# Splitting the experts' weights inside the expert stage, from four raw buffers, and issuing each batch's scatters in three runs

## The chip, the cores and the metric

The kernel runs on one core of a Trainium2 chip (trn2). The metric is the device time of one execution in microseconds; before the change three runs gave 1361.01, 1365.84 and 1365.84, a median of 1365.84. Engines are named as in the profile: PE (TensorE matmuls), PEld (its weight loads), DVE (VectorE), ACT (ScalarE), POOL (GpSimd), SP (SyncE, which here only issues DMAs).

## The reference

The input x is 8 batches of 1024 tokens of 256 numbers, 8192 tokens in all. Each row is normalised (layer norm) and goes two ways, and the results are added:

- Linear attention with 16 heads: Q, K and V from three 256 x 256 products; the norms of Q and K are divided out; 64 random features a head with relu; one sum over the tokens for K times V; a quotient for each token; an output product.
- A mixture of 8 experts: a router picks each token's best two experts, with the two softmax weights scaled to sum 1. An expert takes its tokens in order up to a capacity of 2561 and computes silu(x w1) w2 with a hidden width of 1024.

```
xn  = layernorm(x)
x   = x + attention(xn) + (moe(xn) + xn)
h   = silu(einsum('ech,ehf->ecf', buf, w1))     # buf: each expert's tokens
out = einsum('ecf,efh->ech', h, w2)             # then each token's two rows, weighted and added
```

All arithmetic is to hold float32 accuracy. The kernel gets it from float16 by splitting each operand into a high and a low half and running three passes (high x high, high x low, low x high).

## The kernel before, in words

There are two stages. The **attention stage** takes the 8 batches one after the other, in turns; each turn ends batch b's attention while it prepares batch b + 1. `pe_turn`, `act_turn`, `dve_turn`, `pool_turn` and `sp_turn` write out each engine's order by hand, and semaphores tie them together. The **expert stage** walks 71 tiles of sorted token rows, 64 of 256 rows and 7 of 128. For each tile, `hidden` (L991) runs the first product on PE, ACT applies silu (L669), DVE splits the result (L1553, L1555), `expert_out` (L1007) runs the second product one tile later, ACT scales it (L679), and POOL adds the rows into the output with an indirect DMA (L1184). POOL also loads each tile's row numbers (L1169) and gathers its rows three tiles ahead (L1177); SP transposes the gathered rows by DMA into the tile's input (`rows_turn`, L465).

The steps that the change touches, in a turn b, with batch b's attention half done when its second group of four attention products (`attend`, L863) ends:

- DVE divides (`normalise`, L1402 to L1405), places the tokens in the experts' lists (`place`, L1341 to L1359; its end releases POOL), takes the low halves of Q and K of batch b + 1 (`qk_halves`, L1282), then `norms` (L1288 on), `out_drain` (L1423), `v_over_norm` (L1309 to L1311) and `row_sums` (L1240). Between them stand four `w_low` (L1274).
- POOL issues 16 indirect DMAs that write the tokens' records into the table in DRAM (`scatter`, L1100), then refines the square roots of the second half's norms (`norm_refine`, L1088 to L1093, released by DVE's guess at L1219) and sums V (L1066 to L1070). `v_over_norm` of the second half waits for the refined norms, and PE's `kv_sum` (L832) of the second half waits for `v_over_norm`.
- PE runs `qk_project` (L743) of batch b + 1 for each half, `o_project` (L889) of batch b, `square_sums` (L777), `k_features` (L804), `kv_sum` (L832) and `q_features` (L849).
- The experts' weights are split on the way: in turn b the four parts of expert b (512 KB each: two of w1, two of w2) are loaded into one of two raw buffers (`w_load`, L409), ACT takes the high half (`w_high`, L531), DVE the low half (`w_low`, L1274), both into one of two staging buffers, and SP stores them (`w_store`, L414) into a DRAM tensor `wsplit`. When the attention stage is over, SP loads each expert's split weights (2 MB) into the SBUF area `we` (L517), which overlaps most of the attention stage's buffers. Expert 0's part of `we` overlaps nothing, and it is loaded before the last turn.

After the last turn SP runs this, and `rows_turn` of tile t stands behind the load of expert t + 1:

```
if e == 1:
    sp_turn(sp, B - 1, "tail")
    ... wait for the stores of wsplit, the last outputs and the table ...
if e > 0:
    sp.wait_ge(experts_in, 16 * e)
sp.dma_start(we[:, e * EXPERT:(e + 1) * EXPERT], wsplit[e]...).then_inc(experts_in, 16)
if e > 0:
    rows_turn(sp, e - 1)
```

Of the kernel before, what the change touches and what calls it, by code (L numbers as in the profile page):

```python
# [155 lines left out]
def moe_attention(nc, x, Wq, bq, Wk, bk, Wv, bv, Wo, bo, proj_t, router_t, w1, w2, out):  # L156
# [4 lines left out]
    meta = nc.dram_tensor("slot_table", [META_ROWS, 2], I32, kind="Internal").ap()  # L161
    wsplit = nc.dram_tensor("experts_split", [E, P, 4, 2, 1024], F16, kind="Internal").ap()

    with ExitStack() as ctx:
        def sb(name, shape, dt):
            return ctx.enter_context(nc.sbuf_tensor(name, shape, dt))
# [33 lines left out]

        AREA = 16384 + 166528 + 3072
        EXPERT = 4 * 2 * 1024
        area = sb("area", [P, AREA // 4], F32)
        cursor = [EXPERT // 2]

# [47 lines left out]
        bo_hl = osb[0][0:1, 1, :].bitcast(F16).rearrange("p (h n) -> p h n", h=2)  # L253
        w_raw = [view([1024], F32) for _ in range(2)]
        w_st = [view([2, 1024], F16) for _ in range(2)]
        bn = view([NT, 6], F32)
# [39 lines left out]
        hT = [view([FF // P, 2, TS], F16) for _ in range(2)]  # L296
        y_sb = [view([2, D], F32) for _ in range(2)]


# [46 lines left out]
        out_stored = [sem(f"out_stored{i}") for i in range(2)]  # L346
        w_in = [sem(f"w_in{i}") for i in range(2)]
        w_hi, w_lo = sem("w_hi"), sem("w_lo")
        w_out = [sem(f"w_out{i}") for i in range(2)]
        dve_prep, dve_attn, dve_table = sem("dve_prep"), sem("dve_attn"), sem("dve_table")  # L350
        tab_found = sem("tab_found")
        experts_in = sem("experts_in")
        meta_in = sem("meta_in")
# [42 lines left out]
        w2_rows = w2.rearrange("e f d -> (e f) d")  # L396
        ws_rows = wsplit.rearrange("e p c h n -> (e p) c (h n)")

        def w_load(sp, e, c):

            if c < 2:
                src = w1_rows[bass.ds(e * D + c * P, P), :]
                dst = w_raw[c % 2]
            else:
                src = w2_rows[bass.ds(e * FF + (c - 2) * 4 * P, 4 * P), :].rearrange("(c p) d -> p c d", p=P)
                dst = w_raw[c % 2].rearrange("p (c d) -> p c d", c=4)
# [4 lines left out]
        def w_store(sp, e, c):  # L411
            dst = ws_rows[bass.ds(e * P, P), c, :]
            hold(sp, w_lo, e * 4 + c + 1)
            sp.dma_start(dst, w_st[c % 2].rearrange("p h n -> p (h n)")).then_inc(w_out[c % 2], 16)  # L414

# [52 lines left out]
        def _(sp):  # L468
# [33 lines left out]

            for n in range(2):
                sp.wait_ge(w_out[n], 16 * 2 * (E - 1))
            for e in range(E):
                if e == 1:
                    sp_turn(sp, B - 1, "tail")
                    for n in range(2):
                        sp.wait_ge(w_out[n], 16 * 2 * E)
                    wait_read(sp, "attn", "out3", B - 1)  # L510
                    for n in range(2):
                        sp.wait_ge(out_stored[n], 16 * 2 * B)
                    sp.wait_ge(meta_stored, 16 * TOPK * NT * B)
                    wait_read(sp, "attn", "tab", B - 1)
                if e > 0:
                    sp.wait_ge(experts_in, 16 * e)
                sp.dma_start(we[:, e * EXPERT:(e + 1) * EXPERT],  # L517
                             wsplit[e].rearrange("p c h n -> p (c h n)")).then_inc(experts_in, 16)
                if e > 0:
                    rows_turn(sp, e - 1)  # L520
            sp.wait_ge(experts_in, 16 * E)
            for t in range(E - 1, MT):
                rows_turn(sp, t)


        def w_high(act, e, c, first=False):

            hold(act, w_in[c % 2], (e * 2 + c // 2 + 1) * 16)
            if not (first and c < 2):
                hold(act, w_out[c % 2], (e * 2 + c // 2) * 16)  # L530
            nc.scalar.activation(w_st[c % 2][:, 0, :], w_raw[c % 2], ACT.Copy, scale=R_SCALE).then_inc(w_hi, 1)  # L531

# [73 lines left out]

        def act_turn(act, b, phase, first=False):
            body = phase == "body"
# [35 lines left out]
            if body:  # L644
                resid_rows(act, b + 1, 0)
                qk_read_half(act, b + 1, 1, 0, 4)
                w_high(act, b, 2)
                squares_copy(act, phase, b + 1, 1)
            oT_copy(act, phase, b, 1)
            if not body:  # L650
                w_high(act, b, 2)
# [4 lines left out]
            w_high(act, b, 3)  # L656
            k_relu(act, b + 1, 0)
# [25 lines left out]
        def _(act):  # L683
# [22 lines left out]
            k_relu(act, 0, 1)  # L706
            act_turn(act, 0, "body", first=True)
            for b in range(1, B - 1):
# [4 lines left out]
            for n in range(2):  # L713
                act.wait_ge(out_stored[n], 16 * 2 * B)
                act.wait_ge(w_out[n], 16 * 2 * E)
# [378 lines left out]

        def scatter(pool, b):

            pool.wait_ge(slots_ready, b + 1)
            for n in range(TOPK * NT):
                k, t = n // NT, n % NT
                nc.gpsimd.indirect_dma_start(meta, bass.IndirectOffsetOnAxis(slot_i[:, k, t:t + 1], 0),  # L1100
                                             rec[:, k, t, :], None).then_inc(meta_stored, 16)

        def pool_turn(pool, b, phase):
            if phase == "tail":
                scatter(pool, b)
                return
            for half in range(2):
                x_low(pool, b + 1, half)
            scatter(pool, b)
            norm_refine(pool, b + 1, 1)  # L1110
            v_total(pool, b + 1)
# [159 lines left out]
        def w_low(dve, e, c):  # L1271

            dve.wait_ge(w_hi, e * 4 + c + 1)
            v.scalar_tensor_tensor(w_st[c % 2][:, 1, :], w_raw[c % 2], R_SCALE, w_st[c % 2][:, 0, :],  # L1274
                                   ALU.mult, ALU.subtract).then_inc(w_lo, 1)
# [150 lines left out]
        def dve_turn(dve, b, phase, first=False):  # L1426
# [41 lines left out]
            if body:  # L1468
# [90 lines left out]
        def _(dve):  # L1559
# [60 lines left out]
            def group(g, last=False):  # L1620
                for u in range(LASTG if last else GRP):
                    t = g * GRP + u
                    hidden_split(dve, t, u)

            for n in range(2):
                dve.wait_ge(out_stored[n], 16 * 2 * B)
                dve.wait_ge(w_out[n], 16 * 2 * E)
            for g in range(NG - 1):
# [28 lines left out]
```

## Time and profile before

| | |
|---|---|
| median of 3 runs | 1365.84 us (1361.01 to 1365.84) |
| profiled execution | 1363.75 us, its span 1362.1 us, mean granted clock 0.934 |
| busy in the span | PE 86%, DVE 61%, POOL 51%, ACT 45% |
| attention stage, prologue and eight turns | 0 to about 606 us |
| first expert product | 623.3 us |
| expert stage | 623.3 us to the end |
| chain that ended last | PE 64%, DVE 16%, POOL 7%, "issue" 7%, ACT 4%, DMA 1% |

The span runs from the first to the last instruction; the time of the execution is 1.65 us more. The profile's page cuts the span into 40 slices: DVE is at 60 to 90% in the slices of the attention stage, PE at 40 to 80%; from the 19th slice on PE is at 90% or more and DVE at 40%. "issue" is time in which an engine waited for nothing that the profile shows.

### The profile page before, as it was taken

What the parts mean: (1) busy time and instruction counts of PE and PEld (TensorE: products, weight loads), DVE (VectorE), ACT (ScalarE), POOL (GpSimd) and SP (SyncE); (2) the same over time, 40 slices, a digit from 0 to 9 for tenths busy, and PEclk for the clock granted to TensorE, in tenths of its full rate; (3) what the DMA queues carried; (4) which work ended last, traced back from release to release, by engine and by line L of the source; (5) the groups of instructions that cost most, each with busy time, mean ns of one, the idle gap of its engine ahead of it and who ended that gap; (6) DMA issues with size and microseconds to landing.
All of it is one profiled execution on the core that took longest, in us unless ns stands there. A gap on an engine that the chain in (4) does not pass through costs nothing.

```text
span 1362.1 us, 37786 instructions
## 1 busy us (share of the span) xinstructions
PE 1170.9 (86%) x14168; PEld 941.9 (69%) x14168; DVE 827.8 (61%) x1953; ACT 619.0 (45%) x1101; POOL 696.3 (51%) x646
## 2 busy tenths in 40 slices
PE   4678777878787868546999999999999999999986
PEld 2445455646464646335888888888888888888875
DVE  6789888999889987853444444444444444444432
ACT  4567676777686868232322333233323332333221
POOL 3317281818182827351465555555555555555442
PEclk9889798989798979667999999999999999999999
DMA  4116051515141414149854444445444444444440
GB/s 145 54 33 187 33 186 33 187 34 181 39 161 60 156 33 144 76 148 290 245 89 77 79 75 77 78 75 78 74 77 78 74 77 78 75 78 76 68 56 10
DMA packets 150984, 131.84 MB, mean 97 GB/s; under 512 B 88897, under 2 KB 139330, under 8 KB 149794
## 3 DMA queue, kind: packets, MB, share of 16 engines
q1 hardware_dynamic: 118530, 94.66, 24.3%
q0 software_dynamic: 32288, 34.78, 15.9%
q8 instruction: 127, 2.08, 0.7%
q14 instruction: 39, 0.32, 0.1%
HBM read 60.90 MB, written 51.69 MB: 83 GB/s over the span
## 4 chain that ended last, share of the span: by engine, by line
PE 64%; DVE 16%; POOL 7%; issue 7%; ACT 4%; DMA 1%; SPq 0%; DVEq 0%; ACTq 0%; POOLq 0%
PE bank L1007 26%; PE bank L991 26%; POOL slot_table L1100 4%; DVE area L1380 4%; PE bank L863 3%; PE bank L832 2%; PE bank L849 2%; PE bank L804 2%; PE bank L743 1%; DVE area L1282 1%; PE bank L889 1%; PE bank L768 1%; DVE area L1405 1%; ACT area L558 1%; DVE area L1371 1%
## 5 line engine op out<-in xcount | busy, mean ns | idle before, releaser
L991 PE MATMUL bank<-area 128*128 128x256 f16 (+1 forms) x3408 | 375.8, 269 | 22.4 <-DMA area<-xg 17.9
L1553 DVE TENSOR_SCALAR area<-area 128x512 f16<-128x512 f32 (+1 forms) x284 | 125.2, 441 | 417.7 <-ACT area L669 404.1
L1007 PE MATMUL bank<-area 128*128 x3240 | 365.6, 273 | 5.2 <-DVE area L1555 5.0
L991 PEld LDWEIGHTS bank<-area 128*128 x3408 | 323.6, 98 | 65.3 <-issue 24.8
L1007 PEld LDWEIGHTS bank<-area 128*128 128x128 f16 x3240 | 315.5, 98 | 44.3 <-issue 7.0
L1184 POOL DMA_INDIRECT out_dram<-area,mt x135 | 218.5, 1618 | 221.9 <-ACT area L679 192.8
L1100 POOL DMA_INDIRECT slot_table<-area x128 | 147.2, 1150 | 213.6 <-DVE dump_f L1359 173.4
L669 ACT ACTIVATE area<-bank 128x512 f32<-128x512 f32 (+1 forms) x284 | 163.5, 576 | 186.8 <-PE bank L991 185.6
L679 ACT ACTIVATE area<-bank,mt 128x256 f32<-128x256 f32 x135 | 57.0, 470 | 320.0 <-PE bank L1007 320.0
L1555 DVE SCALAR_TENSOR_TENSOR area<-area 128x512 f16<-128x512 f32 (+1 forms) x284 | 189.5, 667 | 9.8
L1177 POOL DMA_INDIRECT xg<-xn_split,mt x135 | 135.6, 1004 | 43.8 <-issue 40.5
L558 ACT ACTIVATE area<-bank 128x512 f16<-128x512 f32 x128 | 67.0, 602 | 74.9 <-PE bank L863 47.4
L1169 POOL DMA_DIRECT2D mt<-slot_table x71 | 52.7, 742 | 93.7 <-issue 93.7
L743 PE MATMUL bank<-area,w_hl 128*128 128x512 f16 x384 | 90.7, 395 | 1.3 <-ACT area L576 1.3
L1380 DVE SCALAR_TENSOR_TENSOR area<-bank,area 128x512 f16<-128x512 f32 x128 | 79.7, 683 | 11.7 <-ACT area L558 10.5
L863 PEld LDWEIGHTS bank<-area 128*128 128x128 f16 x1536 | 44.9, 105 | 46.3 <-issue 32.9
L863 PE MATMUL bank<-area 128*128 128x34 f16 x1536 | 47.0, 190 | 32.2 <-issue 18.8
L743 PEld LDWEIGHTS bank<-area,w_hl 128*128 128x128 f16 x384 | 37.8, 101 | 47.2 <-issue 8.9
L1061 POOL TENSOR_TENSOR area<-area 128x1024 f16<-128x1024 f32 x16 | 34.9, 2182 | 55.8 <-ACT area L570 55.8
L849 PE MATMUL bank<-area,p_hl 32*128 32x512 f16 x384 | 46.9, 471 | 17.6 <-DVE area L1380 14.8
L804 PE MATMUL bank<-p_hl,area 32*128 32x128 f16 x1536 | 48.6, 226 | 7.7 <-issue 7.7
L768 PE MATMUL bank<-w_hl,area 128*128 128x264 f16 x384 | 50.0, 277 | 5.9 <-ACT area L605 5.9
(190 smaller groups left out, 1353.0 us busy)
## 6 DMA issues: line engine op xcount, KB each, us to landing
area<-in_w_dram SPq DMA_DIRECT2D x32, 512.0 KB
experts_split<-area SPq DMA_DIRECT2D x32, 512.0 KB
area<-experts_split SPq DMA_DIRECT2D x8, 2048.0 KB, 8.0
area<-in_x_dram SPq DMA_DIRECT2D x16, 512.0 KB, 7.4
xn_split<-area SPq DMA_DIRECT2D x16, 512.0 KB, 2.9
out_dram<-area SPq DMA_DIRECT2D x32, 256.0 KB, 5.2
xg<-xn_split,mt POOLq DMA_INDIRECT x135, 2.9
area<-xg SPq DMA_TRANSPOSE x135
```

The costliest lines, as they stand in the source:

```text
L558: nc.scalar.activation(rq[:, p_, 0, :], big[n % BIG_BANKS][:, :], ACT.Relu).then_inc(feat_relu, 1)
L669: nc.scalar.activation(h32[j].rearrange("p a b -> p (a b)")[:, 0:n], big[j][:, 0:n], ACT.Silu, scale=1.0 / R_SCALE).then_inc(mh_silu, 1)
L743: mm = nc.tensor.matmul(big[n][:, :], w_hl[:, wl, k, c0:c0 + P], xT[half][:, xl * KC + k, :], start=(i == 0 and k == 0), stop=(i == 2 and ...
L863: mm = nc.tensor.matmul(dst[:, p_ * KVW:(p_ + 1) * KVW], rq[:, p_, rl, tl * P:(tl + 1) * P], kv_hl[:, kl, p_, :], start=(i == 0), stop=(i ...
L991: mm = nc.tensor.matmul(big[j][:, i2 * n:(i2 + 1) * n], we[:, bass.ds(e * EXPERT + (k * 2048 + wl * 1024 + c * P), P)], moe_xT[t % XT][:, ...
L1007: mm = nc.tensor.matmul(yb[:, a * D:(a + 1) * D], hT[u % 2][:, c, hl, a * P:(a + 1) * P], we[:, bass.ds(e * EXPERT + off, D)], start=(c == ...
L1100: nc.gpsimd.indirect_dma_start(meta, bass.IndirectOffsetOnAxis(slot_i[:, k, t:t + 1], 0), rec[:, k, t, :], None).then_inc(meta_stored, 16)
L1177: nc.gpsimd.indirect_dma_start(xg[:, t % XR, a, :], None, xs, bass.IndirectOffsetOnAxis(mt[:, u % GRP, a, 0:1], 0)).then_inc(rows_in[t % X ...
L1184: nc.gpsimd.indirect_dma_start(orows, bass.IndirectOffsetOnAxis(mt[:, u % GRP, a, 0:1], 0), y_sb[u % 2][:, a, :], None, bounds_check=last_ ...
L1380: v.scalar_tensor_tensor(rq[:, p_, 1, :], big[n % BIG_BANKS][:, :], 0.0, rq[:, p_, 0, :], ALU.max, ALU.subtract).then_inc(qf_split, 1)
L1553: v.tensor_scalar(hi, h, H_SCALE, None, ALU.mult).then_inc(mh_step, 1)
L1555: v.scalar_tensor_tensor(lo, h, H_SCALE, hi, ALU.mult, ALU.subtract).then_inc(mh_split, 1)
```

## The change

The DRAM tensor `wsplit` with its stores, the loads of `we` and the staging buffers go. ACT and DVE write the two halves straight into `we`, for expert 0 in turns 0 to 3 (one part a turn) and for experts 1 to 7 in the expert stage (one part after each of tiles 0 to 27). There are four raw buffers; two of them are kept apart from the area that the stages share, the other two lie at its end and are used in the expert stage alone. PE's wait for an expert's weights is now a wait for DVE's count of low halves. After the last turn SP goes straight to `rows_turn`, with one `w_load` behind each of the turns of tiles 1 to 26. ACT and DVE wait for the last stores of outputs and of normalised rows before the expert stage, where they waited for the stores of `wsplit`. POOL's 16 scatters of a turn, except in the last turn, wait before the 6th for the first `qk_project` of the next batch's second half, and before the 11th for the second output product of the batch's first half.

```diff
-    wsplit = nc.dram_tensor("experts_split", [E, P, 4, 2, 1024], F16, kind="Internal").ap()
...
         def w_load(sp, e, c):
+            raw = w_raw[c % 2 if e == 0 else c]
...
-            if c >= 2:
+            if e == 0 and c >= 2 or e == 1 and c < 2:
                 hold(sp, w_lo, e * 4 + c - 1)
-            sp.dma_start(dst, src).then_inc(w_in[c % 2], 16)
...
+            elif e > 1:
+                hold(sp, w_lo, e * 4 + c - 3)
+            sp.dma_start(dst, src).then_inc(w_in[c % 2 if e == 0 else c], 16)
...
         def sp_turn(sp, b, phase, x_next=True):
-            w_store(sp, b, 0)
-            w_load(sp, b, 2)
-            w_store(sp, b, 1)
-            w_load(sp, b, 3)
             out_store(sp, b, 0)
             out_store(sp, b, 1)
-            w_store(sp, b, 2)
-            if body:
-                w_load(sp, b + 1, 0)
-            w_store(sp, b, 3)
-            if body:
-                w_load(sp, b + 1, 1)
             out_store(sp, b, 2)
             out_store(sp, b, 3)
+            if b < 4:
+                w_load(sp, (b + 2) // 4, (b + 2) % 4)
...
+            sp_turn(sp, B - 1, "tail")
+            for t in range(MT):
                 rows_turn(sp, t)
+                if 1 <= t < 4 * (E - 1) - 1:
+                    w_load(sp, (t + 1) // 4 + 1, (t + 1) % 4)
...
         def act_turn(act, b, phase):
-            w_high(act, b, 0, first)
-            w_high(act, b, 1, first)
...
-                w_high(act, b, 2)
...
-            w_high(act, b, 3)
+            if b < 4:
+                w_high(act, 0, b)
...
             def group(g, first=False, last=False):      # ACT, expert stage
                     silu(act, g * GRP + u, u, first and u == 0)
+                    if g * GRP + u < 4 * (E - 1):
+                        w_high(act, (g * GRP + u) // 4 + 1, u % 4)
...
         def hidden(pe, t, u, first):
-            hold(pe, experts_in, e * 16 + 16)
+            hold(pe, w_lo, e * 4 + 4)
...
+        def scatter(pool, b, phase):
             for n in range(TOPK * NT):
+                if phase == "body" and n == 5:
+                    pool.wait_ge(qk_filled, (b + 1) * QK_USES + 5)
+                if phase == "body" and n == 10:
+                    pool.wait_ge(attn_filled, nth("attn", "out1", b))
...
         def dve_turn(dve, b, phase, first=False):
-            w_low(dve, b, 0)
-            w_low(dve, b, 1)
...
-            w_low(dve, b, 2)
             out_drain(dve, phase, b, 1, first)
-            w_low(dve, b, 3)
+            if b < 4:
+                w_low(dve, 0, b)
...
                     hidden_split(dve, t, u)             # DVE, expert stage
+                    if t < 4 * (E - 1):
+                        w_low(dve, t // 4 + 1, t % 4)
```

## Rows read from the trace of the kernel before

**Rows 1.** Busy time by stretch: PE, PEld, DVE, ACT, POOL, then PEclk, DMA share, GB/s.
```profile
299.10:368.30 69.20, 54.66 (x940) 37.80 (x939) 62.06 (x167) 49.52 (x85) 35.61 (x35) 0.89 0.35 109
...
700.00:800.00 100.00, 100.00 (x919) 89.47 (x917) 45.53 (x80) 30.83 (x57) 58.02 (x49) 1.00 0.46 78
```
**Rows 2.** Chain of waits around the end of attention: start us, us, what.
```profile
604.74 1.35 DVE area L1423 x2
...
623.30 7.19 PE bank L991 x48
...
683.90 2.91 issue
```
**Rows 3.** POOL, SP in order of time: start us, us, engine, line; [idle before <-releaser].
```profile
604.61 1.07 POOL L1177 DMA_INDIRECT xg<-xn_split,mt  x1 [0.30 <-issue]
...
656.21 1.65 POOL L1184 DMA_INDIRECT out_dram<-area,mt  x1 [0.30 <-issue]
...
669.39 1.66 POOL L1184 DMA_INDIRECT out_dram<-area,mt  x1 [0.30 <-issue]
...
614.43 3.23 SPq L465 DMA_TRANSPOSE area<-xg  x2
...
681.58 38.17 SPq L465 DMA_TRANSPOSE area<-xg  x10
```
**Rows 4.** Page, DMA issues: count, median us from issue to landing.
```profile
xg<-xn_split,mt POOLq DMA_INDIRECT x135, 2.9
```
**Rows 5.** POOL in order of time, turn 3: fifth and eleventh scatter, then the refinement.
```profile
311.41 2.01 POOL L1100 DMA_INDIRECT slot_table<-area  x1 [0.31 <-issue]
...
320.31 0.96 POOL L1100 DMA_INDIRECT slot_table<-area  x1 [0.30 <-issue]
...
328.20 0.80 POOL L1088 TENSOR_TENSOR area<-area 128x128 f32<-128x128 f32 x1
...
330.54 1.32 POOL L1088 TENSOR_TENSOR area<-area 128x128 f32<-128x128 f32 x1
...
333.43 0.47 POOL L1088 TENSOR_TENSOR area<-area 128x128 f32<-128x128 f32 x1
```
**Rows 6.** DVE in order of time, turn 3.
```profile
310.24 2.35 DVE L1274 SCALAR_TENSOR_TENSOR area<-area 128x1024 f16<-128x1024 f32 x2
...
327.32 0.23 DVE L1219 TENSOR_SCALAR area<-area 128x128 int32<-128x128 int32 x1
...
330.22 1.32 DVE L1274 SCALAR_TENSOR_TENSOR area<-area 128x1024 f16<-128x1024 f32 x1
...
336.63 0.55 DVE L1309 RECIPROCAL area<-area 128x64 f32<-128x64 f32 x1 [1.69 <-POOL area L1093]
```
**Rows 7.** DVE in order of time, turn 4.
```profile
389.85 0.75 DVE L1282 SCALAR_TENSOR_TENSOR area<-bank,bqk_w,area 128x512 f16<-128x512 f32 x1 [0.41 <-ACT area L540]
```
**Rows 8.** PE in order of time, turn 3, then turns 1 and 6.
```profile
309.67 5.34 PE L743 MATMUL bank<-area,w_hl 128*128 128x512 f16 x24
...
316.99 1.49 PE L889 MATMUL bank<-wo_hl,area 128*128 128x256 f16 x12
...
203.87 0.40 PE L804 MATMUL bank<-p_hl,area 32*128 32x128 f16 x4 [3.65 <-issue]
...
552.53 1.92 PE L832 MATMUL bank<-xg,area 128*32 128x64 f32 x58 [2.71 <-issue]
```
**Rows 9.** Busy time by stretch, the start of turn 1's hole; columns as in rows 1.
```profile
198.00:201.00 3.00, 2.22 (x110) 2.00 (x109) 2.17 (x3) 2.17 (x4) 2.91 (x3) 1.00 1.04 373
```
**Rows 10.** POOL, DVE, ACT in order of time, a steady expert tile; last, ACT's w_high.
```profile
918.84 1.66 POOL L1184 DMA_INDIRECT out_dram<-area,mt  x1 [2.63 <-ACT area L679]
...
919.65 0.55 DVE L1553 TENSOR_SCALAR area<-area 128x512 f16<-128x512 f32 x1 [5.39 <-ACT area L669]
...
917.72 0.84 ACT L679 ACTIVATE area<-bank,mt 128x256 f32<-128x256 f32 x2 [4.64 <-PE bank L1007]
...
602.50 2.02 ACT L531 ACTIVATE area<-area 128x1024 f16<-128x1024 f32 x2
```

More of the change, by code:

```diff
@@ L199, in moe_attention @@
         xg = sb("xg", [P, XR, 2, 2 * D], F16)
-        AREA = 16384 + 166528 + 3072
+        AREA = 177792
         EXPERT = 4 * 2 * 1024
         area = sb("area", [P, AREA // 4], F32)
+        w_raw = [sb(f"w_raw{i}", [P, 1024], F32)[:, :] for i in range(2)]
         cursor = [EXPERT // 2]
@@ L253, in moe_attention @@
         bo_hl = osb[0][0:1, 1, :].bitcast(F16).rearrange("p (h n) -> p h n", h=2)
-        w_raw = [view([1024], F32) for _ in range(2)]
-        w_st = [view([2, 1024], F16) for _ in range(2)]
         bn = view([NT, 6], F32)
@@ L297, in moe_attention @@
         y_sb = [view([2, D], F32) for _ in range(2)]
+        cursor[0] = (AREA - 8192) // 4
+        w_raw += [view([1024], F32) for _ in range(2)]
         weights_loaded = sem("weights_loaded")
@@ L346, in moe_attention @@
         out_stored = [sem(f"out_stored{i}") for i in range(2)]
-        w_in = [sem(f"w_in{i}") for i in range(2)]
+        w_in = [sem(f"w_in{i}") for i in range(4)]
         w_hi, w_lo = sem("w_hi"), sem("w_lo")
-        w_out = [sem(f"w_out{i}") for i in range(2)]
         dve_prep, dve_attn, dve_table = sem("dve_prep"), sem("dve_attn"), sem("dve_table")
         tab_found = sem("tab_found")
-        experts_in = sem("experts_in")
         meta_in = sem("meta_in")
@@ L396, in moe_attention @@
         w2_rows = w2.rearrange("e f d -> (e f) d")
-        ws_rows = wsplit.rearrange("e p c h n -> (e p) c (h n)")
+        we_parts = we.rearrange("p (e c h n) -> p e c h n", e=E, c=4, h=2)
         def w_load(sp, e, c):
+            raw = w_raw[c % 2 if e == 0 else c]
             if c < 2:
                 src = w1_rows[bass.ds(e * D + c * P, P), :]
-                dst = w_raw[c % 2]
+                dst = raw
             else:
                 src = w2_rows[bass.ds(e * FF + (c - 2) * 4 * P, 4 * P), :].rearrange("(c p) d -> p c d", p=P)
-                dst = w_raw[c % 2].rearrange("p (c d) -> p c d", c=4)
-            if c >= 2:
+                dst = raw.rearrange("p (c d) -> p c d", c=4)
+            if e == 0 and c >= 2 or e == 1 and c < 2:
                 hold(sp, w_lo, e * 4 + c - 1)
-            sp.dma_start(dst, src).then_inc(w_in[c % 2], 16)
[L411 to L414, printed above, removed]
+            elif e > 1:
+                hold(sp, w_lo, e * 4 + c - 3)
+            sp.dma_start(dst, src).then_inc(w_in[c % 2 if e == 0 else c], 16)
         def x_load(sp, b, half):
@@ L500, in _, with w_high @@
             sp_turn(sp, B - 2, "body", x_next=False)
[L503 to L522, printed above, removed]
-                rows_turn(sp, t)
[L526 to L531, printed above, removed]
+            sp_turn(sp, B - 1, "tail")
+            for t in range(MT):
+                rows_turn(sp, t)
+                if 1 <= t < 4 * (E - 1) - 1:
+                    w_load(sp, (t + 1) // 4 + 1, (t + 1) % 4)
+        def w_high(act, e, c):
+            raw = c % 2 if e == 0 else c
+            hold(act, w_in[raw], (c // 2 + 1 if e == 0 else e + 2 if c < 2 else e) * 16)
+            nc.scalar.activation(we_parts[:, e, c, 0, :], w_raw[raw], ACT.Copy, scale=R_SCALE).then_inc(w_hi, 1)
         def qk_read_half(act, b, half, n0=0, n1=4):
@@ L605, in oT_copy, with act_turn @@
                 nc.scalar.copy(oT[:, 2 * j:2 * j + 2], src).then_inc(attn_taken, 1)
-        def act_turn(act, b, phase, first=False):
+        def act_turn(act, b, phase):
             body = phase == "body"
@@ L650, in act_turn @@
             if not body:
-                w_high(act, b, 2)
-                w_high(act, b, 3)
                 return
@@ L655, in act_turn @@
             v_copy(act, phase, b + 1, HT + 1)
-            w_high(act, b, 3)
+            if b < 4:
+                w_high(act, 0, b)
             k_relu(act, b + 1, 0)
@@ L706, in _ @@
             k_relu(act, 0, 1)
-            act_turn(act, 0, "body", first=True)
+            act_turn(act, 0, "body")
             for b in range(1, B - 1):
@@ L714, in _ @@
                 act.wait_ge(out_stored[n], 16 * 2 * B)
-                act.wait_ge(w_out[n], 16 * 2 * E)
+                act.wait_ge(xs_stored[n], 16 * B)
             def group(g, first=False, last=False):
@@ L1093, in norm_refine @@
             g.tensor_scalar(norm[:, half], nu, 1e-8 * W_SCALE, None, ALU.add).then_inc(norm_ready, 1)
-        def scatter(pool, b):
+        def scatter(pool, b, phase):
             pool.wait_ge(slots_ready, b + 1)
@@ L1104, in pool_turn @@
             if phase == "tail":
-                scatter(pool, b)
+                scatter(pool, b, phase)
                 return
@@ L1108, in pool_turn @@
                 x_low(pool, b + 1, half)
-            scatter(pool, b)
+            scatter(pool, b, phase)
             norm_refine(pool, b + 1, 1)
```

4 lines of the change are left out of this document (2 added, 2 removed).

## The prediction, made before the changed kernel was run

> **What bounds the kernel now.** I read the busy time by stretch first, then the chain of waits turn by turn, then each engine's order of time where the chain changes hands, and last the rows of the steady tiles.
>
> The two stages have different bounds. In the expert stage PE has no hole: 100 of 100 us [rows 1], and 919 matmuls there at 96 a tile make 9.6 tiles, 10.45 us each. Nothing in that stretch is won by taking work off DVE or ACT. In a turn of attention (69.2 us) DVE is busy for 62.1, PE for 54.7 [rows 1]; the chain goes from engine to engine, and two paths run side by side to the same point, `kv_sum` and `q_features`:
>
> - POOL's: `place` ends, 16 scatters, refinement, `v_over_norm` of the second half, the next `choose`. In turns 2, 4, 5 and 6 the chain runs through the refinement.
> - PE's: `out_drain` of the first half, `square_sums`, `k_features`, `kv_sum`. In turns 0, 1 and 3 the chain runs here, and it has holes: in seven turns 13 pauses in the midst of a row of matmuls, put down to "issue", 2.4 to 4.8 us a turn, 23.9 in all; the longest are the two of [rows 8]. They fall into the stretches where all DMA engines are busy (share 1.04, 373 GB/s at the hole of turn 1 [rows 9]).
>
> Between the stages PE stands still: the last output is drained at 604.74 + 1.35 = 606.1, the first expert product starts at 623.3 [rows 2].
>
> **The change, part by part.** The sum is made against the profiled execution, 1363.75 us (span 1362.1 and 1.65 around it); it lies 2.1 under the median of the three runs.
>
> *The turn between the stages.* SP no longer waits for the landing of the last outputs and of the last split weights, and `rows_turn(0)` no longer stands behind a 2 MB load. What is late next: the drain's end at 606.1 with the last store's issue, or the second gather of tile 0, issued at 604.61 and landing 2.9 later, 607.5 [rows 3, 4]. I take 607.5. From the issue of a tile's transposes to its first product it was 683.90 + 2.91 - 681.58 = 5.2 us for tile 6, when most expert loads were done [rows 2, 3]. So PE starts at 612.7 instead of 623.3: 10.6 us. Ends: transposes as slow as tile 0's were, 623.3 - 614.4 = 8.9 [rows 2, 3], 6.9 us won; gather not last, 606.5 + 5.2, 11.6 won. ACT and DVE still wait for the last stores, but need their data only after the first quarter of a tile.
>
> *Early tiles.* PE waits once, 2.91 us at 683.9 [rows 2], for tile 6's rows: POOL's adds come 13.2 us apart (656.21, 669.39 [rows 3]) while PE's tiles take 10.45. With no 2 MB loads in flight I count the wait as gone: 2.9, at least 0.
>
> *The splits taken out of the turns.* (1) The pair of `w_low` at 310.24 (2.35 us) stands on DVE's path, but what follows, the low halves of Q and K, then waits for ACT: in turn 4 DVE stood 0.41 before the last of them [rows 6, 7], since ACT follows PE's `qk_project`. I take 0 for the pair itself; at most 0.45 a turn. (2) POOL: the fifth scatter takes 2.01 where others take 0.96, and it overlaps that pair; the refinement's products take 0.80 and 1.32 where an undisturbed one takes 0.47, beside the third and the fourth `w_low` [rows 5, 6]. That is 1.05 + 0.33 + 0.85. But the refinement also needs DVE's guess, which ended at 327.55 while POOL was ready at 328.2 [rows 5, 6]: only 0.65 of the 1.05 counts. Turns 0 to 3 keep one split (expert 0's part) where the fourth stood, so the 0.85 stays there. POOL's path wins 1.0 in turns 0 to 3 and 1.8 in turns 4 to 6. (3) The DMA burst in the middle of a turn: two stores and two loads of 512 KB, two outputs of 256 KB, two halves of x, 3.5 MB; 2.0 are left in turns 0 to 3, 1.5 in turns 4 and 5, 0.5 in turn 6, where expert 0's load of 2 MB goes too. The holes should shrink with it. No row shows a turn without the burst, so from both sides: none goes (0), all go (23.9). I take a third in turns 0, 1 and 3 (1.0, 1.5, 1.1) and half in turns 4 and 5; the value is nearer to none, because x and the outputs still come at the same place. With a third of the holes kept out, turn by turn, the later of the two paths gives 1.0, 1.5, 1.0, 1.1, 1.8, 1.8; turn 6, where the second hole (2.71 [rows 8]) follows `kv_sum` of the late half, 3.0. Sum 11.2.
>
> On these holes, the Trainium skill (Runtime: NRT & Kernel Launch, Instruction fetch mechanics) says that each engine's sequencer fetches its own instructions by DMA ahead of need, at a cost mostly hidden. If that held here, the holes would be no fetch and would stay, as in the rival where only the turn pays.
>
> *Splits added to the expert stage.* 28 `w_high` of about 1.0 on ACT and 28 `w_low` of 1.2 to 1.3 on DVE [rows 6, 10], one a tile. ACT stood 4.64 idle before scaling, DVE 5.39 before the next tile's split [rows 10]: both hide them with 3.6 and 4.1 left, cost 0. If that cover went, each further microsecond would be paid 28 times. Behind ACT's wait for a load stand the scaling and the next silu, so PE; but the load is issued some four tiles ahead. Behind SP's wait in `w_load` (a raw buffer's last reader, three tiles back) stand the next transposes, which wait longer for their gather anyway. PE's wait for an expert's parts passes: expert e is finished after 4e tiles, and an expert has about eight.
>
> *The scatters' waits.* Behind them stand the other scatters, the refinement and V's sum, hence `v_over_norm` and PE. In turn 3 the first product of the second half is done a quarter into 309.67 + 5.34, at 311.0; the fifth scatter, without its disturbance, ends at 312.4. The second output product ends at 318.5; the eleventh scatter started at 320.31, and would start at 319.3 [rows 5, 8]. Both waits pass, cost 0, with 1.4 and 0.8 of cover. Where it is gone, a late microsecond moves the refinement by one, up to seven times.
>
> Sum: 10.6 + 2.9 + 11.2 = 24.7; 1363.75 - 24.7 = 1339.1. Medians lay 0 to 2 us above the profiled execution: **1340**.
>
> **Rivals.**
>
> - *Only the turn pays* (1347). The holes stay, PE's path holds the turns, and the POOL path's gain shows only where that path led by itself: about 3. For it: the holes also come in turn 6, without x's load. Against it: each lies in a stretch of full DMA. 1363.75 - 10.6 - 2.9 - 3 = 1347.
> - *All holes go* (1331). Then the POOL path limits: about 1.8 a turn with what slack there is, 5 in turn 6, 17 in all, and the turn pays 11.6: 1363.75 - 11.6 - 2.9 - 17 = 1332, less if the 0.45 of DVE comes too. Against it: 1.5 to 2 MB remain.
> - *The waits bind* (1357). If PE's products come a microsecond after POOL would have gone on, each of seven turns loses its POOL gain and one more: 1363.75 - 13.5 + 7. Against it: 0.8 and 1.4 of cover.
> - *The expert stage is starved* (1415, slower). 28 loads of 512 KB now run beside gathers, transposes and adds. POOL's adds wait for the one before; the 2 MB loads made their period 13.2 instead of 10.45 [rows 1, 3]. POOL has 2.63 a tile to spare [rows 10]; from there on every microsecond is PE's. At the full price 28 x 2.7 = 76. Against it: a quarter of the bytes per tile, and the DMA engines are busy for 0.46 there [rows 1]. The Trainium skill (DMA: Bandwidth & Descriptors, Issuing engines are not separate DMA queues) speaks for it: whichever engine issues them, all transfers share 16 engines and interleave.
>
> **How the numbers follow.** Forecast 0.52, only the turn 0.22, all holes 0.13, waits 0.07, starved 0.06. The forecast's own range is 1333 to 1346. The range reaches to the ends of the unknown costs: 1363.75 - 6.9 - 0 - 3 = 1354 above; below, all holes with some of DVE's 0.45 a turn, 1328. That leaves out the starved case and half of the waits'. Half a percent, 6.8 us, is about what a measurement of this kernel tells from none: faster by more (under 1359) holds for the first three and half of the fourth, 0.90; within, 0.03; slower, 0.07.
>
> **What would show it.** First expert product 6 to 8 us after the last drain's end (17 now), with the transposes right behind the gather; no wait of PE in tiles 1 to 10; tiles still 10.45 apart. In the turns: a fifth scatter near 1.0, PE's holes shorter by a third or more, turns of 67 to 68 us. The forecast is wrong if the turns keep 69, if the holes vanish, if scatters pause before the sixth or eleventh, or if PE waits for rows or for DVE in tiles 0 to 27.

## The result and the profile after

The changed kernel takes **1336.97 us** (median of ten runs, 1334.85 to 1340.39) against 1366.23 of the kernel before (1361.01 to 1374.93): a ratio of 0.978, 95% interval 0.9761 to 0.98. Forecast were 1340 and a range of 1328 to 1354. The profiled execution after took 1338.41 us, its span 1336.8; it is set against the profiled one of before, 1363.75. Line numbers have shifted: `hidden` is now L960, `kv_sum` L801, `k_features` L773, `scatter` L1073, `out_drain` L1396, `w_low` L1247, `w_high` L502.

The busy time by stretch, turn 3 and the 100 us of [rows 1] (columns as there):

```profile
297.60:366.49 68.89, 54.77 (x940) 36.91 (x939) 59.27 (x164) 46.60 (x82) 34.01 (x35) 0.87 0.18 56
700.00:800.00 100.00, 100.00 (x919) 89.63 (x917) 53.02 (x84) 39.01 (x66) 56.15 (x48) 1.00 0.56 124
```

The expert stage has taken the splits in: PE is still busy for 100 of 100 us and makes the same 919 matmuls, while DVE went from 45.5 to 53.0, ACT from 30.8 to 39.0, the DMA share from 0.46 to 0.56. In turn 3 the DMA share halved (0.35 to 0.18) and DVE lost 2.8 us of work, but the turn is 0.31 us shorter and no more.

Between the stages, DVE, POOL, SP and PE in order of time (columns as in [rows 3]):

```profile
594.49 0.69 DVE L1396 SCALAR_TENSOR_TENSOR area<-bank,area 128x512 f32<-128x512 f32 x1 [1.04 <-PE bank L858]
...
592.89 0.97 POOL L1150 DMA_INDIRECT xg<-xn_split,mt  x1 [0.30 <-issue]
...
596.10 5.42 SPq L453 DMA_TRANSPOSE area<-xg  x4
...
602.03 3.38 PE L960 MATMUL bank<-area 128*128 128x256 f16 x15 [7.58 <-DMA area<-xg]
```

The last drain ends at 595.18, the second gather is issued at 592.89 and its landing, 3.2 later, releases the transposes at 596.10; the first product follows 5.9 later. In [rows 2, 3] the transposes started 8.3 after the drain and the product 8.9 after them.

I cut both spans at the same four points: the end of the last attention product of the prologue, the same of the last turn, the first expert product, the end.

| stretch, us | before | after | won | forecast |
|---|---|---|---|---|
| start to the first turn | 91.10 | 93.17 | -2.07 | 0 |
| the seven turns | 493.93 | 480.95 | 12.98 | 11.2 |
| to the first expert product | 38.27 | 27.91 | 10.36 | 10.6 |
| expert stage | 738.80 | 734.77 | 4.03 | 2.9 |

The first row is chance: over the profiles of this study that point lies anywhere from 91.1 to 93.6 us, without regard to what a kernel changes. The turns themselves repeat: in this kernel and in four below that leave them alone, or drop only the scatters' waits, the seven sum to 480.1 to 481.1. By the medians 29.3 us were won and between the two profiled executions 25.3, since that of before lies 2.5 under its median and that of after 1.4 above.

### The profile page after: what moved, and what is told of

It reads as the page before. It is cut to its first block, busy times and chain, and to the rows that moved or that the text cites. A ratio compares the mean times of both kernels' runs of the same rounds, so it can differ in the third digit from the quotient of the medians.

```text
span 1336.8 us, 37711 instructions
## 1 busy us (share of the span) xinstructions
PE 1173.6 (88%) x14168; PEld 943.7 (71%) x14168; DVE 830.8 (62%) x1953; ACT 619.6 (46%) x1101; POOL 683.2 (51%) x646
## 3 DMA queue, kind: packets, MB, share of 16 engines
q8 instruction: 127, 2.08, 0.7%
## 4 chain that ended last, share of the span: by engine, by line
PE 53%; issue 1%; POOL 1%; DMA 1%; DVE 1%; ACT 0%; POOLq 0%; SPq 0%
PE bank L960 26%; PE bank L976 26%; POOL slot_table L1073 1%; DVE area L1526 0%; DMA area<-xg 0%; DVE area L1524 0%; DMA xg<-xn_split,mt 0%; ACT area L636 0%; DMA out_dram<-area,mt 0%; DMA mt<-slot_table 0%; POOLq L1140 0%; POOL out_dram L1157 0%; SPq L453 0%; ACT area L646 0%; POOL xg L1150 0%
## 5 line engine op out<-in xcount | busy, mean ns | idle before, releaser
L960 PE MATMUL bank<-area 128*128 128x256 f16 (+1 forms) x3408 | 375.8, 268 | 8.5 <-DMA area<-xg 7.6
L960 PEld LDWEIGHTS bank<-area 128*128 x3408 | 324.3, 98 | 50.5 <-issue 10.4
L1073 POOL DMA_INDIRECT slot_table<-area x128 | 140.3, 1096 | 212.1 <-DVE dump_f L1332 171.4
L712 PEld LDWEIGHTS bank<-area,w_hl 128*128 128x128 f16 x384 | 38.2, 102 | 47.9 <-issue 10.2
L509 ACT ACTIVATE area<-bank,bqk_w 128x512 f32<-128x512 f32 x64 | 44.5, 695 | 31.2 <-PE bank L712 30.9
L1255 DVE SCALAR_TENSOR_TENSOR area<-bank,bqk_w,area 128x512 f16<-128x512 f32 x64 | 46.4, 747 | 19.2 <-ACT area L511 19.2
```

The lines of the kernel that those rows point to most:

```text
L712: mm = nc.tensor.matmul(big[n][:, :], w_hl[:, wl, k, c0:c0 + P], xT[half][:, xl * KC + k, :], start=(i == 0 and k == 0), stop=(i == 2 and ...
L960: mm = nc.tensor.matmul(big[j][:, i2 * n:(i2 + 1) * n], we[:, bass.ds(e * EXPERT + (k * 2048 + wl * 1024 + c * P), P)], moe_xT[t % XT][:, ...
```

## The experiments

**What holds the turns.** By turn, 0 to 6, the gains are 1.5, 1.4, 0.7, 0.3, 1.6, 2.4, 5.1; forecast were 1.0, 1.5, 1.0, 1.1, 1.8, 1.8, 3.0. In turns 1 and 3 the long pauses are still there, 3.67 and 3.36. PE in order of time after the change, turn 1, where [rows 8] has 3.65:

```profile
202.90 0.29 PE L773 MATMUL bank<-p_hl,area 32*128 32x128 f16 x4 [3.67 <-issue]
```

x's load is issued at 194.84 and its burst ends near 201. So my first theory was that the pauses follow x's load.

```diff
         def sp_turn(sp, b, phase, x_next=True):
-            if body and x_next:
-                x_load(sp, b + 2, 0)
-                x_load(sp, b + 2, 1)
             if body:
                 xs_store(sp, b + 1, 0)
                 xs_store(sp, b + 1, 1)
+            if body and x_next:
+                hold(sp, qk_filled, (b + 1) * QK_USES + 1)
+                x_load(sp, b + 2, 0)
+                x_load(sp, b + 2, 1)
```

> The kernel after, with SP's two loads of x for batch b+2 moved behind the two stores of xs and held until TensorE has made the first product of batch b+1's projection, so that no load of x runs while the features and the attention products are being issued. Theory (the TensorE holes of 1.4 to 3.7 us that are left in turns 0 to 4 follow x's load, since each ends about 2 us after the load's burst and turns 5 and 6, with no load at that place, have nearly none): the holes of turns 0 to 4 fall below 0.7 us each, about 10 us in sum, less what the moved load delays elsewhere; turns 0 to 4 go from 67.6 to 68.9 us to about 66 to 67, and the kernel from 1337 to 1327 to 1333. Rival (the holes belong to a place in the program, whatever is loaded there): they stay at their places and the time stays within 1335 to 1340.

Measured: 1337.6 us (1335.8 to 1337.78), ratio 0.9778 [0.9751, 0.9805]; the turns sum to 481.6. As the rival had it, nothing is won, and yet the pauses are not what they were. PE in turn 1 of this kernel (here `kv_sum` is L802, `k_features` L774), and the DMA view, 199 to 202 and 202 to 204 us:

```profile
199.53 0.28 PE L774 MATMUL bank<-p_hl,area 32*128 32x128 f16 x4 [0.68 <-issue]
201.19 1.10 PE L802 MATMUL bank<-area 128*32 128x64 f32 x64 [1.38 <-DVE area L1285]
202.08 1.09 PE L802 MATMUL bank<-xg,area 128*32 128x64 f32 x60
204.89 0.30 PE L802 MATMUL bank<-xg,area 128*32 128x64 f32 x4 [1.72 <-issue]
```
```profile
DMA packets 0, 0.00 MB, mean 0 GB/s; under 512 B 0, under 2 KB 0, under 8 KB 0
...
DMA packets 1, 0.02 MB, mean 8 GB/s; under 512 B 0, under 2 KB 0, under 8 KB 0
...
q8 instruction: 1, 0.02, 4.2%
```

One long pause became three short ones of nearly the same sum (3.78 and 3.67), with two causes. The first and the third are fetches of PE's own instructions. The only packet between 202 and 204 us is one of the queue "instruction", and PE goes on after it. They also stand at fixed places in the program: the first, as the 3.67 us of the kernel after, four products before a row of 48 ends; the third four before a row of 64 ends. From the one to the other PE issues 4 + 64 + 60 = 128 products, with their weight loads 256 instructions; the profile's page counts 127 packets with 2.08 MB on that queue, 16.4 KB each. The same holds for every pause of the features and sums: counted among all of PE's instructions on record, the sequencer's included, the 13 of before, the 10 of after and the 8 of this kernel all stand 193 to 195 past a multiple of 256. Where PE is that far past N times 256, N packets have landed, and it goes on 1.1 to 1.6 us after the last of them. So PE runs dry at the end of a packet. In the kernel after, the same packet stood behind x's load: it starts with no instruction left to issue before that place, here with 151 left (median of all 127 packets in both kernels 234, at most 288). Its DMA view, 193 to 200 and 200 to 202 us:

```profile
DMA packets 1764, 1.76 MB, mean 251 GB/s; under 512 B 48, under 2 KB 1764, under 8 KB 1764
...
q1 hardware_dynamic: 1764, 1.76, 74.9%
```
```profile
q1 hardware_dynamic: 92, 0.08, 12.3%
q8 instruction: 1, 0.02, 3.1%
```

Seven microseconds of data (x's 1 MB and a 512 KB part of expert 0's weights) without an instruction packet, then the packet, then PE at 202.90. The second pause of the moved load's kernel is a wait for DVE's normed values of V (L1285), which the long fetch had covered: in the kernel after that step ended at 201.23, inside the pause.

**What gave the turns their 13 us.** The splits had taken both engine work and DMA traffic out of the turns; I put each back alone.

```diff
+        def d_high(act, b, c): ...  # 128x1024 copy from a fixed block into w_raw[2..3]
+        def d_low(dve, b, c): ...   # the difference to it, same place
...                                  # at the places of the removed w_high and w_low
```

> The kernel after, with the splits' engine work put back into attention turns 0 to 6 and none of the traffic: three pairs a turn in turns 0 to 3 and four in 4 to 6 (a 128x1024 copy on ACT and a 128x1024 difference on DVE, into buffers that nothing reads). Theory A (the 13 us won in the attention turns came from taking this work off ACT and DVE): the turns go back to 69 to 70 us, turn 6 to 77, the kernel to about 1347 to 1350. Theory B (they came from taking the traffic away): turns within 0.3 us of the kernel after's, the kernel at 1335 to 1340.

Measured: 1346.18 us (1343.61 to 1351.17), 0.9857 [0.9821, 0.9893]; turns 487.96.

```diff
+        def d_store(sp, b, c): ...  # 512 KB, SBUF to DRAM
+        def d_load(sp, b, c): ...   # 512 KB, w1 into w_raw[2..3]
...                                  # at the places of the removed w_store and w_load
```

> The kernel after, with the splits' traffic put back into attention turns 0 to 6 and none of the engine work: four 512 KB stores and three or four 512 KB loads a turn on SP's queue, at the places that they had, with what they wait for. Theory A (the 13 us won in the attention turns came from the work on ACT and DVE): turns within 0.3 us of the kernel after's, the kernel at 1335 to 1340. Theory B (they came from the traffic, by TensorE's holes beside it): the turns go back to 69 to 70 us, turn 6 to 77, the kernel to about 1347 to 1350.

Measured: three of five runs at 1339.6, 1345.32 and 1347.28 us, ratio 0.9818 [0.9773, 0.9862]; the other two took 1363.71 and 3007.86, the last of which nothing here explains. The profiled execution, that of 1363.71, had a granted clock of 0.95 in the expert stage where the kernel after had 1.00, so only the turns are read from it: 488.57. In them its clock was 0.85 against 0.87.

Neither theory holds alone: the work gives back 7.0 of the 13.0, the traffic 7.6. Of these 7.6, PE's waits of 0.2 us and more make up 5.7; the other 1.9 may be the lower clock. They do it in the same part of the turn by different waits. PE in order of time, the work put back (turn 3, `kv_sum` L827), then the traffic put back (turn 1, `k_features` L804):

```profile
340.93 1.22 PE L827 MATMUL bank<-area 128*32 128x64 f32 x64 [3.33 <-DVE area L1317]
```
```profile
202.96 0.40 PE L804 MATMUL bank<-p_hl,area 32*128 32x128 f16 x4 [4.50 <-issue]
```

Summed over the seven turns, from PE's rows with idle time of 0.2 us and more:

| us | turns | pauses "issue" in features and sums | waits for V's normed values | waits for the copy of K times V |
|---|---|---|---|---|
| before | 493.9 | 23.9 | 0.4 | 1.2 |
| after | 481.0 | 14.3 | 0.9 | 0.9 |
| x's load moved | 481.6 | 8.0 | 4.9 | 6.2 |
| work back | 488.0 | 8.7 | 10.7 | 2.5 |
| traffic back | 488.6 | 23.9 | 0 | 0.7 |

The traffic alone makes the pauses of the kernel before; the work alone makes PE wait for DVE's values. In the kernel before, the long pauses covered that wait; 0.4 in the column of V's values agrees with it. That they cover each other shows in the kernels with the same turns, too: in the four mentioned above the pauses come to 11.7 to 14.1 and the waits for V to 1.1 to 3.9, while the three columns together stay at 15.5 to 16.5 (16.1 in the kernel after). The three columns together account for 9.4 of the 13.0 us between before and after, for 5.8 of the 7.0 of the work and for 8.5 where the traffic gave back 7.6, so other waits shrank there. Between before and after, 1.6 more stands at `square_sums` (11.7 and 10.2 us of waits for `out_drain`) and 2.9 at waits of `kv_sum` for ACT's relu of the features (3.5 and 0.7, not brought back by the work, 0.3, or the traffic, 0.7); smaller ones go the other way.

**The waits of the scatters.**

```diff
-                if phase == "body" and n == 5:
-                    pool.wait_ge(qk_filled, (b + 1) * QK_USES + 5)
-                if phase == "body" and n == 10:
-                    pool.wait_ge(attn_filled, nth("attn", "out1", b))
```

> The kernel after without GpSimd's two waits for TensorE's progress among each batch's scatters. Theory (the waits cost nothing and win nothing, since the queue stands at them for 0.3 us, as between any two scatters): the same, 1335 to 1340, turns within 0.3 us. Rival 1 (the waits win: scatters held off let TensorE's instructions or x's load through): holes grow by 0.5 us or more a turn, 1341 to 1345. Rival 2 (the waits bind, the refinement and the resid rows come late): turns shorten by 0.5 us, about 1333.

Measured: 1336.81 us (1335.57 to 1337.57), 0.9778 [0.9746, 0.981], turns 480.1: no effect. In the kernel after, POOL's scatters of turn 3 show why (the fifth, the tenth and the eleventh):

```profile
309.90 0.95 POOL L1073 DMA_INDIRECT slot_table<-area  x1 [0.30 <-issue]
...
316.49 0.96 POOL L1073 DMA_INDIRECT slot_table<-area  x1 [0.31 <-issue]
317.75 0.96 POOL L1073 DMA_INDIRECT slot_table<-area  x1 [0.30 <-PE bank L858]
```

The eleventh was released by PE, but after 0.30 us, the gap that stands between any two; in the seven turns only the eleventh of turn 6 came later, after 0.66. The fifth takes 0.95 where [rows 5] had 2.01.

**The turn between the stages.** First the landing waits ahead of the first transpose, then with a 2 MB load behind them.

```diff
             sp_turn(sp, B - 1, "tail")
+            wait_read(sp, "attn", "out3", B - 1)
+            for n in range(2):
+                sp.wait_ge(out_stored[n], 16 * 2 * B)
+            sp.wait_ge(meta_stored, 16 * TOPK * NT * B)
+            wait_read(sp, "attn", "tab", B - 1)
+            sp.dma_start(...expert 7's region..., ...2 MB of w1...)   # second run only
             for t in range(MT):
```

> The kernel after with the first of the removed steps put back ahead of the expert stage: SP waits, before its first transpose, for all eight batches' outputs to have landed, for the scatters to have landed and for the slot counts to be read. Theory (the 10.4 us won between the last attend product and the first expert product came in part from these waits, which stood last, since the last output store lands after the first gather): the stretch grows from 27.9 us to 30.4 to 32.8 and the kernel by 2.5 to 4.9, to 1339.5 to 1342. Rival (they ran beside GpSimd's scatters, table loads and gather, which set the stretch alone): it stays 27.9 us and the kernel at 1335 to 1340.

Measured: 1339.58 us (1338.6 to 1340.81), 0.9796 [0.9752, 0.984], 2.6 more than the kernel after by medians, with intervals that overlap. In the profile the stretch is 29.1 us against 27.9: 1.2, less than the theory's 2.5. In the eight kernels of this study that leave the stretch as the change made it, it takes 26.3 to 28.9, so 1.2 is hardly told from nothing. The transposes start at 596.62 with attention ended at 572.30, 2.3 later than without the waits, but the product then follows in 4.8 instead of 5.9.

> As the run with the landing waits, with a load of 2 MB (4 x 512 KB of the experts' weights, into the region of expert 7, split over again later) put in SP's queue between those waits and the first transpose. Theory (the transposes then stand behind 2 MB that moves at some 370 GB/s): 3 to 6 us on top of the landing waits, the stretch 34 to 38 us as in the kernel before (38.3), the kernel 1343 to 1347. Rival (the load lies beside the gather and the transposes and costs nothing): the stretch is that of the run with the landing waits.

Measured: 1344.87 us (1342.46 to 1345.04), 0.9832 [0.9788, 0.9876]; the stretch 34.6, 5.5 more. SP's rows, and PE's first product at 606.08:

```profile
595.45 0.38 SPq L498 DMA_DIRECT2D area<-in_w_dram  x1
595.87 8.57 SPq L454 DMA_TRANSPOSE area<-xg  x4
```

From these transposes to the product it is 10.2 us, 4.3 more than in the kernel after, while the 2 MB move beside them (334 GB/s and a DMA share of 1.14 between 600 and 606 us). Of the 10.4 won, the load is 5.5, clear of that spread, and the landing waits 1.2. The rest, 3.7, wasn't put back by a run; two of SP's rows of before bear on it:

```profile
604.85 2.75 SPq L414 DMA_DIRECT2D experts_split<-area  x2
607.64 2.46 SPq L434 DMA_DIRECT2D out_dram<-area  x2
```

SP issued the last outputs' stores there until 610.10, 4.0 after the drain, because `w_store` stood ahead of them, and after the change until 595.58, 0.4 after it.

**The splits in the expert stage.**

```diff
+            if 0 < e < E - 1:       # ACT; the same on DVE ahead of w_low
+                nc.scalar.activation(we_parts[:, E - 1, c, 0, :], w_raw[raw], ACT.Copy, scale=R_SCALE)
             nc.scalar.activation(we_parts[:, e, c, 0, :], ...).then_inc(w_hi, 1)
```

> The kernel after with the splits of the experts 1 to 6 in the expert stage done twice (24 more 128x1024 copies on ACT and 24 more differences on VectorE, into expert 7's region, which is written over later). Theory (they lie beside TensorE with room of 3.6 us on ACT and 4.1 us on VectorE in a tile of some 10.5 us): the same, 1335 to 1340. Rival (the room is taken already): each of the 24 tiles 1 to 2 us longer, 1360 or more.

Measured: 1336.66 us (1335.67 to 1337.56), 0.9787 [0.9752, 0.9821], the expert stage 734.9 against 734.8: free, even done twice. In order of time, ACT's scaling and DVE's next split in a tile of the kernel after, then in this one:

```profile
703.65 0.84 ACT L646 ACTIVATE area<-bank,mt 128x256 f32<-128x256 f32 x2 [3.70 <-PE bank L976]
705.59 0.56 DVE L1524 TENSOR_SCALAR area<-area 128x512 f16<-128x512 f32 x1 [4.26 <-ACT area L636]
```
```profile
702.99 0.84 ACT L648 ACTIVATE area<-bank,mt 128x256 f32<-128x256 f32 x2 [2.75 <-PE bank L978]
704.93 0.56 DVE L1529 TENSOR_SCALAR area<-area 128x512 f16<-128x512 f32 x1 [2.30 <-ACT area L638]
```

The room on ACT and DVE was 4.64 and 5.39 before [rows 10], 3.70 and 4.26 after, and 2.75 and 2.30 when doubled.

**Can the two floors be taken away together?** DVE's chain shortened, without and with x's load moved:

```diff
+                norms(dve, phase, b + 1, 1)
                 if b + 2 < B:
                     row_sums(dve, b + 2)
-                norms(dve, phase, b + 1, 1)
             out_drain(dve, phase, b, 1, first)
-            if b < 4:
-                w_low(dve, 0, b)
             if body:
                 ...
                 v_over_norm(dve, b + 1, 1, chp)
+            if b < 4:
+                w_low(dve, 0, b)
...
-            ch.step(v.tensor_copy(dst[:, :, :, HD:HD + 1], rnf))
+            ch.step(v.tensor_tensor(dst[:, :, :, HD:HD + 1], rnf, rnf, ALU.max))
```

> The kernel after, with VectorE's chain to the second half of the normed values shortened: the guess of the norms ahead of the row sums of batch b+2 (1.2 us earlier), the difference of the split moved behind the normed values (0.85 us of a stall in GpSimd's refinement in turns 0 to 3), and the 1.72 us copy, which stands beside a GpSimd sum, done as a maximum of two same inputs (0.3 us). Theory (in turns 1 and 3 TensorE's holes have two causes of nearly the same size at the same place: the fetch of its instructions behind x's load, and this chain of VectorE; the fetch ends last here): 1 to 2 us faster in all, from turns 0, 2 and 5, 1335 to 1337; turns 1 and 3 keep a hole of 3 us. Rival (VectorE's chain is the cause, and the fetch only lies there): holes below 1 us in turns 0 to 5, 6 to 9 us faster, 1328 to 1331.

> Both: VectorE's chain shortened as in the run before, and x's load moved behind the stores of xs as in the first run. Theory (two causes at one place, each covering the other): with both gone TensorE's holes of 1.4 to 3.7 us in turns 0 to 4 fall to the instruction fetches that nothing hinders, 0.7 to 1.9 us a turn; turns of about 66 to 67.5 us, 5 to 8 us faster than the kernel after, 1329 to 1332, where x's load moved alone won nothing. Rival (the holes are neither): the same as the run with VectorE's chain alone.

Measured: 1340.09 us (1339.1 to 1341.8), 0.9798 [0.9764, 0.9831], and 1340.22 (1335.93 to 1341.22), 0.9794 [0.9759, 0.9829]. Both theories miss: the turns sum to 483.2 and 483.4, longer than before these edits. In the second kernel pauses fell to 8.2 and waits for V to 1.0, but the waits for the copy of K times V rose to 12.4. DVE in turn 1 and what PE then waits for:

```profile
199.49 2.29 DVE L1248 SCALAR_TENSOR_TENSOR area<-w_raw,area 128x1024 f16<-128x1024 f32 x1
...
207.49 0.66 PE L900 MATMUL bank<-ident,area 128*128 128x128 f32 x2 [1.95 <-DVE area L1407]
```

The split's difference, put behind V, takes 2.29 us there, and all that DVE does next comes later. And the maximum took 1.79 where the copy took 1.72: it isn't the operation that is slow but POOL's sum beside it. So again, with the pair of the split earlier, where DVE waits 1.6 us for PE in these two kernels, and POOL's sums held until V is written:

```diff
             if body:
                 ...
                 v_over_norm(dve, b + 1, 0, chp)
+            if b < 4:
+                w_low(dve, 0, b)
+            if body:
+                norms(dve, phase, b + 1, 1)
                 if b + 2 < B:
                     row_sums(dve, b + 2)
...                                        # and w_high ahead of squares_copy(1)
         def v_total(pool, b):
             wait_read(pool, "prep", "v7", b, hold)
+            hold(pool, vp_ready, b * 2 + 2)
```

> The kernel after with the same chain of VectorE shortened in another way: the guess ahead of the row sums; the split's pair of operations earlier (the copy before ACT's copy of the squares, the difference ahead of the guess, where VectorE waits 1.6 us for TensorE); and GpSimd's three sums held until VectorE has written the normed values, so that the 128x64 copy takes 0.25 us in place of 1.72. Theory (the run with the difference behind the normed values lost there what it won in the features, 2.0 to 4.2 us in turns 0 to 3, because the choice of experts came later; the fetches of instructions are what is left): no wait of TensorE on the ranks' transposes above 1 us, holes in the features at 1.5 to 3.5 us a turn where x's load delays a fetch; turns 66.5 to 68.5 us, 2 to 5 us faster than the kernel after, 1332 to 1335. Rival (the sums, held back, bind: TensorE waits for them by 0.5 to 2 us a turn): the same or slower, 1336 to 1345.

> The run before and x's load moved behind the stores of xs. Theory (two causes at one place, each covering the other): the holes in the features fall to fetches that no burst delays, 0.9 to 2.3 us a turn; turns 66 to 67.5 us, 4 to 8 us faster than the kernel after, 1329 to 1333. Rival (the fetches set the pace of these features whatever else is moved): no faster than the run before.

Measured: 1337.83 us (1334.22 to 1339.46), 0.9796 [0.9768, 0.9824], the same as the kernel after, not the 2 to 5 us faster of the theory: waits for V are gone (0), the pauses stay (14.0), as x's load still delays the fetch. With x's load moved too: **1331.87 us** (1325.79 to 1336.11), 0.9754 [0.9721, 0.9786], 5.1 us under the kernel after by medians; the intervals still overlap. Turns 476.7, pauses 9.6, waits for V 0, for the copy 7.1. DVE in turn 1 without x's load moved, copy and product:

```profile
196.62 0.24 DVE L1284 COPY area<-area 128x64 f32<-128x64 f32 x1
196.73 1.22 DVE L1285 TENSOR_TENSOR area<-area 128x1024 f32<-128x1024 f32 x1
```

Either cause removed alone wins nothing (481.6 and 480.2 against 481.0); both together win 4.3 us in the turns, all in turns 0 to 3, where each is 1.4 to 1.8 shorter. Turns 4 and 5 are 0.9 and 1.2 longer; why was not followed up.

## Why the prediction came out near, point by point

- **The turn between the stages** (forecast 10.6, measured 10.4) held step by step: the gather's landing released the transposes, 1.4 after the drain forecast and 0.9 found; the transposes took 5.9 to the first product, not 5.2. That the 2 MB load was the larger part was shown; the landing waits' 1.2 lies within the spread, and that the late output stores were the rest was only read.
- **Early tiles** (forecast 2.9, measured 4.0): the wait of tile 6 [rows 2] is gone, and so is another of 0.47 in tile 1. The remaining 0.6 is within the spread of this stage, 734.2 to 735.6 over the kernels that leave it alone and were profiled at the same granted clock.
- **Splits in the expert stage** (forecast 0) and **the scatters' waits** (forecast 0): shown, each by its own run. The room left, forecast 3.6 and 4.1, was 3.70 and 4.26.
- **The turns** (forecast 11.2, measured 13.0): the sum came near, but the step that failed is its distribution over the turns, "with a third of the holes kept out". Of the 23.9 us of pauses 9.6 went, 40%, but not in equal shares: turn 3 lost none (3.33 before, 3.77 after) and paid 0.3 where 1.1 was forecast, so that it kept its 69 us, a sign that the prediction itself had named; turn 6 lost 4.1 of 4.8 and paid 5.1 where 3.0 was. That turn 6's 2.1 more made up for turn 3's 0.8 less is luck. The pauses are packets of instructions, and what counts is whether a burst stands in front of the packet at that moment: x's load does in turns 0 to 4, none does in turn 6. The prediction counted x's halves in turn 5 too, where none is issued (the last at 403.85, in turn 4), and read that the holes fall where all DMA engines are busy; four of the 13 (0.78, 1.59, 1.17 and 1.09 us) have at most three packets beside them. The Trainium skill (Runtime: NRT & Kernel Launch, Instruction fetch mechanics) calls the fetches mostly hidden. The trace agrees for 42 of the 52 packets in the turns; the other ten make PE pause, 14.3 us in all after the change and 8.0 with x's load out of the way.
- **The two paths** were named rightly as POOL's and PE's, and each was given its own gain, the later of the two counting. POOL's gain can be read by itself, from the first scatter to the end of the refinement: 31.3 to 32.6 us before, 30.5 to 30.9 after in turns 0 to 3 and 29.7 to 30.0 in turns 4 to 6, and 31.6 to 32.7 again with the work put back. The means won are 1.2 and 2.2, where 1.0 and 1.8 were forecast. The two runs that put work and traffic back gave 7.0 and 7.6 where 13.0 was won, 14.6 together: what they cost overlaps, most of all in turn 2, where they give 2.1 and 1.8 and 0.7 was won.
- **The rival "all holes go"** adds up to less than it says: 1.8 in each of six turns and 5 are 15.8, not 17. It did not come: 14.3 us of pauses stayed.
- **The prologue** (forecast 0, measured -2.1) was a draw, as its spread over the other profiles shows. In the profiled execution it hid the turns' extra gain.

## What to carry to other kernels

When a pause ends last, list what else would end just before it at the same point; take both away in one run, since each alone shows nothing. A pause that the profile puts down to "issue", and that stands at the same instruction whatever is moved, is to be held against the instruction packets of the DMA view: here the engine paid for a load that was under way ahead of its packet. Work that is moved into a stage whose engine never waits costs nothing as long as it fits beside it, and its cover can be measured by doing it twice.

## What was new about the hardware

- PE's instructions arrive in packets of 16.4 KB, 256 instructions; each starts with at most 288 instructions left to issue, and PE goes on 1.1 to 1.6 us after a packet that it waited for has landed. Where its products are short, it paused at a packet's end for up to 1.9 us with no other transfer in flight, and for up to 4.5 us with 512 KB loads in front of the packet.
- A 128x64 copy on DVE took 1.72 us beside POOL's 128x1024 sum and 0.24 when POOL was held; a maximum of two inputs in its place took 1.79. The Trainium skill (SBUF — State Buffer, Who interferes with whom) says that DVE and POOL share one pair of ports, which a copy on DVE can take and whoever issues first holds for its whole instruction, and that a DVE instruction with two inputs from SBUF contends with POOL's reads. The trace agrees: in turn 1 of the kernel after the sum began first, at 197.71, and ran to 200.05, the copy to 200.14, and in the second kernel of the first try the maximum, with its two inputs, ended with the sum as well (198.47 and 198.35).
